# Weighing the expert outputs ahead of the decays in a fused state-space and mixture-of-experts kernel

**Profile.** One profiled execution on the slowest core, in us unless ns is written; L12 is line 12 of the kernel. 1 busy time (PEld: TensorE's weight loads), 2 busy tenths in 40 slices (PEclk: granted clock), 3 DMA queues, 4 the chain that ended last, 5 costly groups with the idle time before them and its releaser, 6 DMA issues. The chain is left out here.

```text
span 1924.2 us, 21299 instructions
## 1 busy us (share of the span) xinstructions
PE 1545.9 (80%) x7346; PEld 989.4 (51%) x7346; DVE 1551.8 (81%) x2280; ACT 1295.3 (67%) x2333; POOL 349.1 (18%) x420
## 2 busy tenths in 40 slices
PE   6364257856687899889988899879998887999998
PEld 2121033533265655556554656556565655677776
DVE  3999899889998979899898989898898999623130
ACT  3434425772487668776877768776878776776866
POOL 0001000220022112211222221212212221222222
PEclk9576567976798899899998999899998999999999
DMA  3356545784478667776778667966777776643334
GB/s 90 66 119 139 116 101 106 150 168 88 90 143 167 124 121 145 151 143 126 153 147 165 118 126 146 175 126 127 145 150 143 148 153 127 127 77 66 66 72 83
DMA packets 86698, 240.06 MB, mean 125 GB/s; under 512 B 7565, under 2 KB 34240, under 8 KB 67520
## 3 DMA queue, kind: packets, MB, share of 16 engines
q0 software_dynamic: 58320, 223.37, 61.1%
q1 hardware_dynamic: 28272, 15.34, 2.7%
HBM read 11.14 MB, written 4.19 MB: 8 GB/s over the span
## 5 line engine op out<-in xcount | busy, mean ns | idle before, releaser
L908 DVE TENSOR_TENSOR_SCAN hs<-dA,hs 128x1024 f32<-128x1024 f32 x256 | 572.5, 2278 | 4.2 <-ACT dA L561 1.2
L1310 PE MATMUL ffn_bank<-fnT,w1s 128*128 128x512 f32 x928 | 501.3, 661 | 74.4 <-ACT wout_tmp L597 44.0
L1322 PEld LDWEIGHTS ffn_bank<-w2s,hid 128*128 128x128 f32 x3328 | 418.1, 198 | 31.0 <-issue 22.0
L1322 PE MATMUL ffn_bank<-w2s,hid 128*128 128x128 f32 x3328 | 417.8, 281 | 0.0
L1270 PE MATMUL bc_bank<-bcs,sel 96*128 96x512 bf16 x512 | 224.4, 445 | 238.2 <-DVE hs L919 184.0
L605 ACT ACTIVATE hid<-ffn_bank 128x512 f32<-128x512 f32 x464 | 266.0, 598 | 145.3 <-PE ffn_bank L1310 144.3
L898 DVE TENSOR_TENSOR hs<-du,bc_bank 128x1024 f32<-128x1024 f32 x256 | 301.4, 1214 | 72.5 <-DMA ypost<-hs 48.2
L455 POOL DMA_DIRECT2D xres<-wout_tmp x256 | 240.6, 996 | 606.7 <-ACT wout_tmp L597 557.5
L1310 PEld LDWEIGHTS ffn_bank<-fnT,w1s 128*128 128x128 f32 x928 | 186.4, 210 | 291.0 <-issue 147.2
L919 DVE TENSOR_TENSOR hs<-hs,bc_bank 128x1024 f32<-128x1024 f32 x256 | 301.9, 1218 | 19.5 <-PE bc_bank L1270 15.7
L597 ACT ACTIVATE wout_tmp<-ffn_bank,wt 128x128 f32<-128x128 f32 x832 | 235.1, 382 | 88.6 <-PE ffn_bank L1322 86.3
(11 more groups left out here) (190 smaller groups left out, 1388.3 us busy)
## 6 DMA issues: line engine op xcount, KB each, us to landing
ypost<-hs POOLq DMA_DIRECT2D x128, 1024.0 KB, 7.3
xres<-wout_tmp POOLq DMA_DIRECT2D x256, 256.0 KB, 5.7
delta<-du POOLq DMA_DIRECT2D x14, 1024.0 KB, 7.8
delta<-soft POOLq DMA_DIRECT2D x7, 1024.0 KB, 12.7
piX<-in_x SPq DMA_DIRECT2D x8, 512.0 KB, 6.1
xres<-in_x SPq DMA_DIRECT2D x8, 512.0 KB, 6.0
out<-xres SPq DMA_DIRECT2D x8, 512.0 KB, 3.2
w1s<-in_w SPq DMA_DIRECT2D x1, 1024.0 KB, 6.7
```

The lines of the kernel that those rows point to most:

```text
L908: last = nc.vector.tensor_tensor_scan(h[:, dh, :], dA[(n + q) % 3][:, dh, :], h[:, dh, :], 0.0, ALU.mult, ALU.add)
L1310: nc.tensor.matmul(ffn_bank[bank][:, :], w1s[:, e, fc * P:(fc + 1) * P], fnT[f][:, th * BANK:(th + 1) * BANK], start=True, stop=True).then ...
L1322: last = nc.tensor.matmul(ffn_bank[bank][:, tb * C:(tb + 1) * C], hid[:, v, fc, tb * P:(tb + 1) * P], w2s[:, e, fc, :], start=(fc == 0), s ...
```

**Starting point.**

| quantity | value |
| --- | --- |
| time, median of 3 | 1926.06 us (1924.34 to 1926.14) |
| the profiled execution | 1925.91 us, span 1924.2 us |
| TensorE busy | 1545.9 us (80%) |
| VectorE busy | 1551.8 us (81%) |
| ScalarE busy | 1295.3 us (67%) |
| GpSimd busy | 349.1 us (18%) |
| one scan of half a state (VectorE, x256) | 2278 ns |
| one decay (ScalarE, x128) | 2012 ns |
| one quarter of a weighing (ScalarE, x1024) | 382 ns from ffn_bank, 368 ns from bc_bank |

**Task.**

```python
# state-space layer, per row (delta, Bm, Cm, xs, z come from projections of xn)
delta = softplus(xp[..., :1] * dt_w[:, 0] + dt_b)
dA = exp(delta[..., None] * A)
dBx = delta[..., None] * Bm[:, :, None, :] * xs[..., None]
h = dA_t * h + dBx_t; y_t = einsum('bdn,bn->bd', h, C_t)      # scan over 1024 steps
out = (y + xs * D) * silu(z) @ out_w
# expert layer
topk_vals, topk_idx = top_k(tokens @ router_w.T, 2); weights = softmax(topk_vals)
h = gelu(einsum('td,edf->etf', tokens, w1)); out_all = einsum('etf,efd->etd', h, w2)
output = sum(weights * gathered(out_all, topk_idx))
# whole
x = x + ssm(layernorm(x)); x = x + ffn(layernorm(x))
x = x + attention(layernorm(x)); x = x + ffn(layernorm(x))
```

**Patch.** In ScalarE's program the weighings 1, 2 and 3 of a slot (and, in slots where no SiLU is made, the two copies of turned activations) stand ahead of both decays. Before, the order was decay, weighings 1 and 2, decay, weighing 3. The weighing 0 stays where it is, and so does everything behind the decays; sign_rest still stands between the two decays.

```diff
--- before.py
+++ after.py
@@ -766,23 +766,22 @@
                         prep_raw(i + 1, 1 - q, 1)
                         prep_soft(i + 1, 1 - q)
 
+                    if not silus and mslot == "A2" and m:
+                        norm_turned(i, LN_FFN2, 0)
+                    if experts:
+                        weigh_expert(i, f, g, 1)
+                        weigh_expert(i, f, g, 2)
+                    if not silus and mslot == "A2" and m:
+                        norm_turned(i, LN_FFN2, 1)
+                    if experts:
+                        weigh_expert(i, f, g, 3)
                     for n in (2 * s + 2, 2 * s + 3):
                         if n < NS and has(i, 0):
                             decay(i, q, n)
                         if n >= NS and p:
                             decay(i + 1, 1 - q, n - NS)
-                        if n % 2 == 0:
-                            if not silus and mslot == "A2" and m:
-                                norm_turned(i, LN_FFN2, 0)
-                            if experts:
-                                weigh_expert(i, f, g, 1)
-                                weigh_expert(i, f, g, 2)
-                            if not silus and mslot == "A2" and m:
-                                norm_turned(i, LN_FFN2, 1)
                         if slot == "A2" and n % 2 == 0 and p:
                             sign_rest(i + 1, 1 - q)
-                    if experts:
-                        weigh_expert(i, f, g, 3)
                     if slot == "B1" and p:
                         silu_set()
                         for k in range(DH * TH if i == 0 else 0):
```

**Predicted.** VectorE was taken to set the time up to about 1655 us, where the scans end. The sum was 1926.1 + 6.6 (store waits) - 3 (TensorE's banks, net) = about 1930 us, range 1918 to 1940.

**After the run.** Change in run time: +2.9%.

| kernel | median us | ratio to before | 95% interval |
| --- | --- | --- | --- |
| before | 1925.2 | | |
| after | 1979.6 (1978.5 to 1981.4) | 1.0288 | 1.0270 to 1.0306 |

What follows compares the result with a forecast made beforehand.

Steps and rivals of the forecast that it cites:

- Making both decays later costs nothing by itself: On VectorE, in the scans: it hardly ever waits for the decays themselves, so making both later was put at no cost.
- the net effect of TensorE's part: TensorE waits less for freed banks, GELUs start no earlier, decays no longer fill gaps: -0.5 us a round, about -3 us.
- all that VectorE still waits for: VectorE until the scans end: 48.2 us in 14 waits for accumulating stores of state buffers, 24.0 us for a broadcast.
- The sign change moves back by one weighing, and VectorE waits 1.1 us longer for the store in A3, six times: Slot A2: du's sign change about 1.1 us later, delaying the store of state 13; +6.6 us over six rounds.
- The rival outcome: About 1917 us: freed banks cut broadcast waits 2 us a round, earlier A1 stores clear the queue; chance of faster 0.25.

**Why the prediction was wrong.**

The forecast was 1930 us, 1918 to 1940. Measured were 1979.6 us, +54 us, 2.9%. The direction that it held likeliest was right, the growth was more than ten times the 4 us forecast, and the range missed.

**Main cause: the GELUs and small results of ScalarE come late.** ScalarE used to make its two decays in the gaps in which it has to wait for TensorE's expert outputs anyway. With the weighings first it idles in these gaps (waits for outputs in ffn_bank 132.7 us, 86.3 before) and then makes 3.9 us of decays, between the last weighing and everything else: the next slot's GELUs and small results that VectorE needs. From a slot's first weighing to the next GELU it took 1.8 us longer in the mean of the six slots B0, B1, B3, A0, A1 and A3 (rounds 3 to 6). TensorE has to wait for a GELU to free a bank, the broadcasts stand behind these matmuls in its order, and VectorE, which sets the time until the scans end, waited 33.4 us more for broadcasts, 23.2 us more for small results of ScalarE and 7.9 us more for decays, less 10.5 us at stores. The delay as such was tested without any reordering: in the old order, 1.28 us of useless work behind the last weighing of 36 slots cost 23.3 us, twice that cost 61.0 us, with the same waits growing; the GELUs came 1.3 and 2.3 us later, less and more than with the change. And with the three weighings in one block but behind both decays, the kernel took 3.6 us more than the old order (ratio 1.0021), not 54.

This is not the whole loss. In slots B2 and A2 the GELUs come no later than before, and the new order in these two alone still cost 14.2 us: VectorE's waits for stores grew by 4.3 us, for decays by 3.7 us and for broadcasts by 7.1 us. Some of the latter goes with TensorE's clock: several short waits of TensorE became one of 3.99 us, after which its matmuls ran at half the clock. Over the whole kernel the clock explains little, 0.878 with the change, 0.881 before, and 0.886 in the run that lost 23.3 us.

**"Making both decays later costs nothing by itself": wrong.** The step was drawn from the fact that VectorE hardly waited for a decay (1.2 us in all). That fact tells how much slack the decay's reader has, and even that was used up in places (9.1 us with the change). It says nothing of what stands behind the decays on ScalarE.

**The step that failed: that the GELUs merely start no earlier, and that the net effect of TensorE's part is -0.5 us a round, -3 us in all.** This term has the wrong sign and is too small by far: the waits for broadcasts and for what ScalarE makes grew by 64.5 us. The first half of the thought came true: the waits of TensorE for weighed banks fell from 44.0 to 3.6 us. But what it waited for next was the GELU: those waits rose from 30.3 to 139.5 us. In B1 of round 4 the next GELU came 14.5 us after the first weighing and not 11.4. (Not all of these waits come of late GELUs: 43.8 us of them stand in A3, behind the weighings of A2, where the GELU is on time and the wait takes the place of earlier ones.) The forecast did mention that decays would no longer fill a gap, but set it off against the freed banks without a price of its own. The price was in the trace of before: weighings that wait for nothing while decays stand between them, an output every 2.0 us, a weighing in 1.1 us; the difference, three times, is idle time that the decays no longer use. Besides, the forecast named waits for stores and for the broadcasts of B_n as all that VectorE still waits for. Its waits before also held 15.7 us for the broadcasts of C_n and 20.7 us for small results of ScalarE, and these grew by 7.1 and 23.2 us.

**"The sign change moves back by one weighing, and VectorE waits 1.1 us longer for the store in A3, six times": right in size, a small part of the whole.** In round 4, from the table load to the sign change it takes 6.20 us with the change (1046.23 to 1052.43) and took 5.21 before (1016.02 to 1021.23), and VectorE's wait in A3 was 3.96 us against 2.89. Over the seven rounds these waits grew by 6.1 us (24.4 to 30.5), and 6.6 had been forecast. With the new order in B2 and A2 alone the waits for stores rose by 4.3 us in all. With the full change they fell by 10.5 us in all, those in A2 from 23.8 to 7.3 us, since VectorE came to the earlier store of A2 late for other reasons: a wait that is listed before is no fixed cost when new waits come in front of it. Leaving slot A2 in the old order saved 20 us of the 54, of which 13 us are waits for stores; so beside the other slots' new order that of A2 costs more than the 6.6 us forecast. Which part of the 20 us is the sign change and which the later decays of A2 was not tested. The other 35 us arise with A2 untouched.

**The rival outcome** of 1917 us, by banks freed earlier, did not come about: freed banks are of use only if ScalarE can take what is put into them.

What stays open: the parts do not add up slot by slot. B1 alone cost 7.3 us and B2 with A2 14.2 us, and waits shift between slots from one mix to the next. Slots A0, A1, A3, B0 and B3 were not run alone. The clock's share in single slots was read at one place and not tested by itself. So for the new order in B2 and A2 alone, the waits that grew are shown, and what share of its 14.2 us each cause has is not.

**What to carry to other kernels.**

Work that fills an engine's unavoidable wait for another engine is free where it stands, and costs time elsewhere if others wait for what then stands behind it: here a delay of 1.28 us in each of 36 slots reached the end of the kernel by half, one of twice that by two thirds. Before moving it, look at the engine's idle time in the new order, not only at how urgent the moved work's own result is: here ScalarE, busy for 66% of the span, had no slack between its last weighing and its next GELU. A block of instructions that each wait for a slower producer belongs behind the independent work. With the decays ahead of the whole block the kernel was within 0.4% of the old order, with the decays behind it 2.9% slower.

**What the runs showed of the hardware.**

I had not expected that merging short waits of TensorE into one could cost its clock. Waits of 0.90, 1.58 and 0.78 us left the granted clock at 1.00. With the new order in slots B2 and A2 alone, one wait of 3.99 us stood in the same place; the clock fell to 0.50 in it and stood there for over 5 us after it had ended, and matmuls that took 3.00 us took 5.64.

Two equal function-table loads in a row leave one in the program: of 48 written, 36 ran. Each takes 1.28 us, and where the kernel before has one between a weighing and a SiLU, the weighing ends at 886.51 us and the SiLU starts at 887.81. The Trainium skill, "ScalarE: Activation LUTs", section "What ACT_TABLE_LOAD costs", gives some 1283 ns for the load, which the trace shows too (1283 ns), and 2.66 us for a switch with the drain; here the measurement decides, and a switch costs the 1.3 us between the two instructions.
